# An eight-core transformer layer on Trainium2: the opening, the passage between its halves and its tail in a new order

## The chip, the cores and the metric

The kernel runs on the eight cores of one Trainium2 chip, the same program on each. Every core has its own batch row (2048 tokens of 1024 features, float32); all read the same weights. The time is that of the slowest core, in microseconds of device time.

## The reference

One pre-norm layer without learned norm weights. The scores are taken between the normalised input itself and the keys, without a scale.

```python
def attn(x, W):                       # W: [2048, 1024]
    K, V = split(x @ W.T)             # keys and values, 1024 features each
    attn = softmax(x @ K^T + causal mask)
    return x + attn @ V
def ffn(x, rail_maker, rail_up_proj, w_cproj):
    y = einsum('btri,hrij->bthrj', x as 64 rails of 16, rail_maker)
    z = einsum('bthrj,hrkj->bthrk', y, rail_up_proj)
    return gelu(z) @ w_cproj.T        # 16384 -> 1024
x = x + attn(layernorm(x), W)
x = x + ffn(layernorm(x), ...)
```

## The kernel before

**Tiles.** The 2048 tokens are 16 tiles of 128 (NT = 16); the 1024 features are 8 chunks of 128 (NCH = 8). Matrix operands are bf16, sums are float32 in PSUM, which has eight banks of 512 float32 columns. The semaphores between the five engines are all written out by hand; each engine runs its list strictly in order, and the lists are what the change rewrites.

**Opening.** SyncE loads the x tiles in order (`sync_program`, L171 to L174; tiles 5 and 6 wait for value weight chunks 5 and 6). POOL sets constants and two index tables (L209 to L216), then loads the eight chunks of value weights `wv_bf` (L217, L218). VectorE makes the identity `eye` from the index tables. For each x tile, VectorE takes statistics (`v_norm1`, L716), ScalarE computes 1/std and writes the normalised tile to `xlroll` (L759 to L776), TensorE transposes it (`t_norm_transpose`, eight transposes) and VectorE copies the result to `xl_fm` (`v_norm_out`); tiles 10 to 15 are transposed by DMA instead (L175 to L178). TensorE then makes the values (`t_values`): 16 matmuls a tile, two for each weight chunk. Tiles 0 to 3 advance together, chunk by chunk, in the banks given by `values_at`; tile 3 is in banks 0 and 1. From tile 4 on the tiles run one after another, with the transposes of the next tile between two tiles. The sums are copied to `vt` by ScalarE (`a_values_out`, tiles 0 and 1) and VectorE (`v_values_out`, all others). POOL also scales each x tile for the residual and issues the key weights at tiles 4 to 11 (L224 to L231).

**Keys and scores.** Keys are made in 16 groups of 16 matmuls (`t_keys`): eight for the first 1024 tokens, with the small rail weight products (`t_rail_weights`) among them, and eight for the last 1024 tokens, one behind each of the scores 0 to 7. For row tile q: TensorE makes scores (`t_scores`, banks 0 to 3), VectorE masks and takes the maximum (`v_rowmax`), ScalarE takes the exponentials (`a_exp_rows`), SyncE transposes them by DMA into one of two buffers `PT_of(q)` (L184), TensorE multiplies with the values two tiles later (`t_prob_values`, q - 2), VectorE adds to x and takes statistics (`v_attend`, `v_stats`), ScalarE finishes the norm (`a_norm2`), POOL writes the normalised tile (`g_norm2`) and SyncE transposes it into `xl_fm`. Scores of tile q + 1 wait for the exponentials of tile q.

**Second half.** 64 blocks (NB), each of 256 + 256 tokens by 1024 hidden features, take two products pairs `pi` each. `t_rails` makes the hidden features in four banks, ScalarE applies gelu (`a_gelu_out`), and the output product of a pair is done as seven products of 4 matmuls (`t_p1` to `t_p7`) on sums and differences: of the hidden features (S1 to S4, VectorE) and of the weights `wlo`, `whi` (T1 to T4, POOL; T2 and T4 of the first unit on VectorE). VectorE drains each product (`v_drain`, L676) into `x_t` or into the shared part `U`; the first half of a pair is loaded back into bank 3 by ScalarE (`a_first_half`, L825) so that p2 adds to it, and copied out again (`a_first_half_out`). TensorE's order in a pair is p1, p5, p7, p6, p3, p2, p4, with rails between. A Gelu and an Ln or Exp need different tables on ScalarE.

**Tail.** In the last unit POOL adds `U` to three halves of each pair of tiles (L264 to L272), and SyncE stores whole tiles; for the last pair VectorE does two of the sums (L661, L663), in front of its last two drains.

Of the kernel before, what the change touches and what calls it, by code (L numbers as in the profile page):

```python
# [6 lines left out]
F32 = mybir.dt.float32  # L7
# [14 lines left out]
def build_nc():  # L22
# [37 lines left out]
    warm = sb("warm", [128, 1], F32, 67488)  # L60
# [7 lines left out]
    PT_hi = [sb("PT_hia", [128, 16, 128], BF16, 80384), sb("PT_hib", [128, 16, 128], BF16, 207360)]  # L68
    abA = sb("abA", [128, NCH, 4, 128], BF16, 84480)
# [79 lines left out]
    def PT_of(q):  # L149
        return PT_lo[q % 2] if q < 8 else PT_hi[q % 2]  # L150
# [19 lines left out]
    def sync_program(e):  # L170
        for q in range(NT):  # L171
            if 5 <= q <= 6:
                e.wait_ge(d_wv[q], 16)
            e.dma_start(out=x_t[:, q, :], in_=x_h[q * 128:(q + 1) * 128, :]).then_inc(d_x[q], 16)  # L174
# [16 lines left out]
        for tt in range(8):  # L191
            if tt < 7:
                e.wait_ge(g_fin, 2 * tt + 2)
                e.dma_start(out=y_h[(tt + 8) * 128:(tt + 9) * 128, :], in_=x_t[:, tt + 8, :]).then_inc(d_y, 16)
                e.wait_ge(a_out, 8 * (NU - 1) + tt + 1)
                e.dma_start(out=y_h[tt * 128:(tt + 1) * 128, :], in_=x_t[:, tt, :]).then_inc(d_y, 16)
        e.wait_ge(g_fin, 15)
        e.dma_start(out=y_h[1920:2048, 512:1024], in_=x_t[:, 15, 512:1024]).then_inc(d_y, 16)
        e.wait_ge(a_out, 8 * NU)
        e.wait_ge(v_cpe, 48 * NU - 1)  # L200
        e.dma_start(out=y_h[896:1024, :], in_=x_t[:, 7, :]).then_inc(d_y, 16)
        e.wait_ge(v_cpe, 48 * NU)
        e.dma_start(out=y_h[1920:2048, 0:512], in_=x_t[:, 15, 0:512]).then_inc(d_y, 16)
        e.wait_ge(d_y, 17 * 16)
        e.nop()

    def gpsimd_program(e):
        e.memset(ceps[:], EPS)  # L209
# [7 lines left out]
        for c in range(NCH):  # L217
# [17 lines left out]
        for q in range(NT):  # L235
# [672 lines left out]
```

## Time and profile before

| | |
|---|---|
| runs shown | 1104.48, 1106.11, 1130.44 us |
| median | 1106.11 us |
| the profiled execution | 1106.55 us, slowest core's span 1105.0 us |
| spans of the eight cores | 1100.5 to 1105.0 us |
| TensorE busy | 1072.7 us, 97% of the span |
| VectorE, ScalarE, POOL busy | 785.9, 470.6, 437.7 us |
| bytes moved by DMA | 67.98 MB |

The time is the device time of one execution; the span is what lies between the first and the last instruction of the slowest core, and the profile is of that execution. Busy shares are of the span. TensorE's matmuls overlap, so that a row's time for a few of them is a little more than their spacing.

### The profile page before, as it was taken

How to read it: one execution, taken by the hardware profiler on the slowest of the kernel's cores; microseconds unless marked ns; L12 is line 12 of the kernel's file. 1: busy time of each engine (PE TensorE's matmuls, PEld its weight loads, DVE VectorE, ACT ScalarE, POOL GpSimd, SP SyncE). 2: the span in 40 equal slices, each digit the busy share in tenths (PEclk: the TensorE clock that was granted, in tenths of full speed). 3: DMA queues.
4: the chain of work that ended last, by engine and by line, in shares of the span. 5: the costliest groups of instructions: out<-in, count | busy, mean ns of one | idle time of the engine just before them, and what ended most of it. 6: DMA issues, size and time to landing. Idle time of an engine off the chain costs nothing.

```text
span 1105.0 us, 17455 instructions; the slowest of 8 cores (1100.5 to 1105.0 us)
## 1 busy us (share of the span) xinstructions
PE 1072.7 (97%) x5312; PEld 465.6 (42%) x5312; DVE 785.9 (71%) x1213; ACT 470.6 (43%) x607; POOL 437.7 (40%) x460
## 2 busy tenths in 40 slices
PE   4899999998999999999999999999999999999997
PEld 2444444443444444444444444444444444444443
DVE  3660345536887878778887877787878878887786
ACT  4443332124544444444444444444444444444442
POOL 4320011127343443526162626343443526162655
PEclk9999999999999999999999999999999999999999
DMA  9965023476532415050505051332415050505025
GB/s 197 232 86 77 12 41 61 72 107 97 80 39 38 58 21 77 1 78 1 77 1 77 3 74 20 58 39 40 57 21 76 2 77 1 77 1 77 1 114 191
DMA packets 67015, 67.98 MB, mean 62 GB/s; under 512 B 44016, under 2 KB 44016, under 8 KB 66672
## 3 DMA queue, kind: packets, MB, share of 16 engines
q0 software_dynamic: 21024, 39.86, 25.4%
q1 hardware_dynamic: 45904, 27.01, 10.0%
q8 instruction: 49, 0.80, 0.3%
q14 instruction: 38, 0.31, 0.1%
HBM read 88.08 MB, written 8.39 MB: 87 GB/s over the span
## 4 chain that ended last, share of the span: by engine, by line
PE 92%; DMA 3%; DVE 2%; issue 1%; ACT 1%; DVEq 0%; POOL 0%; ACTq 0%; SPq 0%; POOLq 0%
PE PS L511 71%; PE PS L452 5%; PE PS L479 4%; PE PS L426 4%; PE PS L503 4%; PE PS L437 3%; DMA abB<-abp 1%; DMA PT_hib<-P_hi 1%; DMA xl_fm<-xlroll 1%; PE PS L412 0%; ACT xlroll L776 0%; DVE bnst L721 0%; DVE bnst L722 0%; DMA x_t<-x 0%; DVE negmax L742 0%
## 5 line engine op out<-in xcount | busy, mean ns | idle before, releaser
L676 DVE TENSOR_TENSOR x_t<-PS,x_t 128x512 f32<-128x512 f32 x640 | 438.2, 686 | 169.7 <-PE PS L511 167.3
L868 ACT ACTIVATE h<-PS 128x2048 bf16<-128x2048 f32 x128 | 240.3, 1877 | 192.9 <-PE PS L503 192.9
L511 PE MATMUL PS<-T,h 128*128 128x512 bf16 x1024 | 264.3, 381 | 0.1
L301 POOL TENSOR_TENSOR T<-wlo 128x512 bf16<-128x512 bf16 x64 | 71.9, 1147 | 301.8 <-DVE S L714 301.8
L301 POOL TENSOR_TENSOR T<-whi,T 128x512 bf16<-128x512 bf16 x120 | 138.8, 1189 | 57.5 <-DVE S L714 55.4
L829 ACT COPY x_t<-PS 128x512 f32<-128x512 f32 x128 | 74.8, 584 | 186.8 <-PE PS L511 186.8
L511 PEld LDWEIGHTS PS<-T,h 128*128 128x128 bf16 x1024 | 95.2, 98 | 121.3 <-issue 16.6
L511 PE MATMUL PS<-whi,h 128*128 128x512 bf16 x512 | 132.0, 380 | 2.1 <-ACT PS L825 2.1
L511 PE MATMUL PS<-wlo,h 128*128 128x512 bf16 x512 | 132.3, 381 | 0.0
L511 PE MATMUL PS<-T,S 128*128 128x512 bf16 x512 | 131.4, 379 | 0.7 <-DVE x_t L676 0.7
L511 PE MATMUL PS<-whi,S 128*128 128x512 bf16 x512 | 131.3, 379 | 0.2
L511 PE MATMUL PS<-wlo,S 128*128 128x512 bf16 x512 | 131.4, 379 | 0.0
L825 ACT COPY PS<-x_t 128x512 f32<-128x512 f32 x128 | 75.8, 592 | 73.3 <-DVE x_t L676 73.3
L676 DVE TENSOR_TENSOR U<-PS,U 128x512 f32<-128x512 f32 x120 | 81.3, 678 | 0.2 <-PE PS L511 0.2
L301 POOL TENSOR_TENSOR wlo<-whi,wlo 128x512 bf16<-128x512 bf16 x64 | 77.5, 1240 | 2.4 <-POOL T L301 0.4
L511 PEld LDWEIGHTS PS<-wlo,h 128*128 128x128 bf16 x512 | 50.3, 98 | 61.1 <-issue 1.7
L511 PEld LDWEIGHTS PS<-T,S 128*128 128x128 bf16 x512 | 50.0, 98 | 61.4 <-issue 1.2
L511 PEld LDWEIGHTS PS<-wlo,S 128*128 128x128 bf16 x512 | 50.0, 98 | 60.4 <-issue 0.2
L511 PEld LDWEIGHTS PS<-whi,S 128*128 128x128 bf16 x512 | 48.7, 98 | 63.1 <-issue 10.4
L284 POOL TENSOR_SCALAR xlroll<-x_t,rstd,nmr 128x1024 bf16<-128x1024 f32 x15 | 18.3, 1217 | 140.8 <-ACT nmr L860 140.8
L511 PEld LDWEIGHTS PS<-whi,h 128*128 128x128 bf16 x512 | 44.9, 98 | 62.4 <-issue 17.0
L452 PE MATMUL PS<-kf,xl_fm 128*128 128x512 bf16 (+3 forms) x320 | 61.4, 347 | 1.6 <-ACT kf L837 1.0
(83 smaller groups left out, 921.4 us busy)
## 6 DMA issues: line engine op xcount, KB each, us to landing
wlo<-wcT POOLq DMA_DIRECT2D x64, 256.0 KB, 7.9
whi<-wcT POOLq DMA_DIRECT2D x64, 256.0 KB, 12.1
x_t<-x SPq DMA_DIRECT2D x16, 512.0 KB, 11.3
y<-x_t SPq DMA_DIRECT2D x15, 512.0 KB, 3.5
wv_bf<-wvT POOLq DMA_DIRECT2D x8, 256.0 KB, 16.2
wk_bf<-wkT POOLq DMA_DIRECT2D x8, 256.0 KB, 5.7
abA<-abp POOLq DMA_DIRECT2D x1, 1024.0 KB, 10.0
abB<-abp POOLq DMA_DIRECT2D x1, 1024.0 KB, 16.3
```

Source lines behind the costliest of these rows:

```text
L284: e.tensor_scalar(out=xl2(q), in0=x_t[:, q, :], scalar1=rstd[:, q:q + 1], scalar2=nmr[:, q:q + 1], op0=ALU.mult, op1=ALU.add).then_inc(g_x ...
L301: i = e.tensor_tensor(out=out[:, z, :], in0=a[:, z, :], in1=b[:, z, :], op=ALU.subtract)
L426: i = e.matmul(PS[:, po + eh * 512: po + eh * 512 + 512], xl_fm[:, c, qt * 128:(qt + 1) * 128], wv_bf[:, c, eh * 512:(eh + 1) * 512], star ...
L437: i = e.matmul(bank(bk + kbb), wk_bf[:, c, j * 128:(j + 1) * 128], xl_fm[:, c, t0:t0 + 512], start=(c == 0), stop=(c == NCH - 1))
L452: i = e.matmul(PS[:, kb * 512: kb * 512 + wdt], xl_fm[:, c, q * 128:(q + 1) * 128], kf[:, c, kb * 512: kb * 512 + wdt], start=(c == 0), st ...
L479: i = e.matmul(bank(4 + 2 * (q % 2) + eh), PT_of(q)[:, kt, :], vt[:, kt, eh * 512:(eh + 1) * 512], start=(kt == 0), stop=(kt == q))
L503: i = e.matmul(bank(bk + zi).rearrange("p (s t) -> p s t", s=2), railw[r0:r0 + 32, cc, hh, :], rows[r0:r0 + 32], start=True, stop=True)
L511: i = e.matmul(bank(bk), A[:, z, j * 128:(j + 1) * 128], B[:, z, :], start=(first and z == 0), stop=(z == 3), skip_group_check=True)
L676: e.tensor_tensor(out=acc, in0=bank(bk), in1=acc, op=ALU.add).then_inc(v_cpe, 1)
L825: e.copy(out=bank(3), in_=x_t[:, pi % 8, 0:512]).then_inc(a_pre, 1)
L829: e.copy(out=x_t[:, pi % 8, 0:512], in_=bank(3)).then_inc(a_out, 1)
L868: e.activation(out=h[Bk % 2][:, R % 2, :, :, :].rearrange("p z s t -> p z (s t)"), in_=bank(bk, 4).rearrange("p (z k) -> p z k", k=512), f ...
```

## The change

- POOL issues value weight chunks 0 and 1 before the constants. x tiles 3 to 6 each wait for chunk 0, 2, 4 and 6.
- TensorE first runs 64 matmuls on the identity into bank 7 (`t_busy`), and 20 more between its first two groups of transposes. They give no result. The values of tiles 0 to 3 follow a new order by hand, by chunks as they arrive, and from tile 4 on the next tile's transposes stand in the middle of a tile's values. VectorE's opening list is reordered; ScalarE takes out the values of tiles 0, 1, 2, 4, 5 and 6, VectorE those of 3 and 7 to 15.
- The first group of the second half of the keys, `t_keys(e, 1, 0, 4)`, goes to bank 4 ahead of the first scores; groups 1 to 7 follow scores 0 to 6.
- Row tile 15's transposed exponentials get a buffer `PT_last`.
- ScalarE loads tables by dummy activations (`a_table`) ahead of the first gelus. Gelu 0 comes before norm 13, norm 15 behind gelu 3. POOL does T1 before norm 12 and T3 before norm 13. VectorE's `v_attend` of tile 15 stands behind the first drain and its statistics behind the last drain of pair 0.
- The last pair is p1, p5, p6, p7, p2, p3, p4. In the last unit, each sum with `U` is made when its operands are there, and stored in halves; for the last pair POOL does two sums and VectorE one, before its last two drains.

The diff, cut to its core:

```diff
     def sync_program(e):
         for q in range(NT):
-            if 5 <= q <= 6:
-                e.wait_ge(d_wv[q], 16)
+            if 3 <= q <= 6:
+                e.wait_ge(d_wv[2 * (q - 3)], 16)
...
-                if q >= 2:
+                if q == 15:
+                    e.wait_ge(d_pt[1], of_tile(13))
+                elif q >= 2:
                     e.wait_ge(p_pv, q - 1)
...
     def gpsimd_program(e):
+        for c in range(2):
+            e.dma_start(out=wv_bf[:, c, :], in_=wvT_h[c * 128:(c + 1) * 128, :]).then_inc(d_wv[c], 16)
...
-            g_norm2(e, q)
-            if q == 12:
                 g_T1(e, 0)
             if q == 13:
                 g_T3(e, 0)
+            g_norm2(e, q)
...
+            e.wait_ge(v_cpe, 6 * pi + 4)
+            g_add_U(e, x_t[:, tt + 8, 512:1024], tt)
+            e.wait_ge(v_cpe, 6 * pi + 5)
+            g_add_U(e, x_t[:, tt, 512:1024], tt)
             e.wait_ge(v_cpe, 6 * pi + 6)
...
+            g_add_U(e, x_t[:, tt + 8, 0:512], tt)
+        e.wait_ge(v_cpe, 6 * (8 * NU - 1) + 3)
+        g_add_U(e, x_t[:, 7, 512:1024], 7)
+        g_add_U(e, x_t[:, 15, 0:512], 7)
...
     def tensor_program(e):
         e.wait_ge(v_eye, 1)
...
+        t_busy(e, 64)
+        t_norm_transpose(e, 0, 0)
+        t_busy(e, 20)
+        t_norm_transpose(e, 1, 1)
+        t_values(e, 0, 0, 1)
+        t_values(e, 1, 0, 1)
+        t_values(e, 0, 1, 2)
+        t_values(e, 1, 1, 2)
+        t_norm_transpose(e, 2, 0)
...
+        for c in range(5, 7):
+            for qt in range(3):
+                t_values(e, qt, c, c + 1)
+        t_values(e, 3, 0, 4)
+        t_values(e, 0, 7, 8)
+        t_values(e, 1, 7, 8)
+        t_values(e, 3, 4, 7)
+        t_values(e, 2, 7, 8)
         e.wait_ge(a_ve, 1)
         t_norm_transpose(e, 4, 2)
+        t_values(e, 3, 7, 8)
...
+            t_values(e, q, 0, 4)
+            if q == 4:
+                t_norm_transpose(e, 5, 3)
+            elif q < NP - 1:
+                if q == 5:
                     e.wait_ge(v_ve, 1)
...
+                t_norm_transpose(e, q + 1, (q + 1) % 2)
+            t_values(e, q, 4, NCH)
...
+        t_keys(e, 1, 0, 4)
         for q in range(NT + 2):
...
+            if q < NCH - 1:
+                e.wait_ge(a_ke, NCH + q + 1 if q else NCH)
+                t_keys(e, 1, q + 1, 2)
...
+    def t_busy(e, n):
+        for _ in range(n):
+            e.matmul(PS[:, 7 * 512:7 * 512 + 128], eye[:], eye[:], start=True, stop=True)
...
                 v_drain(e, pi, 1, 0, x_t[:, tt, 0:512])
+                if pi == 0:
+                    v_attend(e, NT - 1)
...
+        pi = 8 * NU - 1
+        v_drain(e, pi, 1, 0, x_t[:, 7, 0:512])
+        v_drain(e, pi, 2, 1, x_t[:, 15, 512:1024])
+        v_drain(e, pi, 3, 0, U[:, 7, :])
+        e.wait_ge(v_cpe, 6 * pi + 2)
+        v_drain(e, pi, 4, 2, x_t[:, 15, 512:1024])
+        e.wait_ge(v_cpe, 6 * pi + 4)
+        e.tensor_tensor(out=x_t[:, 15, 512:1024], in0=x_t[:, 15, 512:1024], in1=U[:, 7, :],
+                        op=ALU.add).then_inc(v_u, 1)
+        e.wait_ge(g_fin, 22)
+        v_drain(e, pi, 6, 1, x_t[:, 7, 512:1024])
+        e.wait_ge(g_fin, 23)
+        v_drain(e, pi, 7, 2, x_t[:, 15, 0:512])
...
+        a_table(e, AF.Gelu, 1)
+        a_gelu_out(e, 0, 0)
         a_norm2(e, NT - 3)
...
+        a_table(e, AF.Gelu, 2)
         a_gelu_out(e, 1, 0)
+        a_table(e, AF.Ln, 3)
         a_norm2(e, NT - 2)
...
+        a_table(e, AF.Gelu, 4)
         for Bk in range(NB):
             if Bk == 0:
                 a_first_half(e, 0)
                 a_gelu_out(e, 2, 4)
                 a_first_half_out(e, 0)
+                a_first_half(e, 1)
                 a_gelu_out(e, 3, 4)
...
+                a_norm2(e, NT - 1)
+                a_first_half_out(e, 1)
+                a_table(e, AF.Gelu, 5)
+                continue
...
+    def a_table(e, func, i):
+        e.activation(out=warm[:, i:i + 1], in_=cone[:], func=func)
```

## Rows read from the trace of the kernel before

**Rows 1.** Head of the page.
```profile
span 1105.0 us, 17455 instructions; the slowest of 8 cores (1100.5 to 1105.0 us)
```
**Rows 2.** Timeline of TensorE, opening: start us, us, engine, line, operation, tiles, count [idle before].
```profile
15.78 4.87 PE L426 MATMUL PS<-wv_bf,xl_fm 128*128 128x512 bf16 x12
...
22.04 11.38 PE L426 MATMUL PS<-wv_bf,xl_fm 128*128 128x512 bf16 x52 [0.94 <-DVE xl_fm L729]
...
39.38 0.61 PE L412 MATMUL PS<-eye,xlroll 128*128 128x128 bf16 x8 [1.82 <-ACT xlroll L776]
...
83.83 17.43 PE L437 MATMUL PS<-xl_fm,wk_bf 128*128 128x512 bf16 x80
```
**Rows 3.** Waits of TensorE, whole span: us in total, times, longest us.
```profile
PE PS L412 <- ACT xlroll L776: 16.4, 5, 8.9
```
**Rows 4.** The value weights' tile view: duration ns min/median/max, first and last start us.
```profile
L218 POOL DMA_DIRECT2D wv_bf<-wvT x8: 553/582/702, 1.7 to 5.5; - x8
...
DMA to landing us min/median/max: 9.5/16.2/20.3
```
**Rows 5.** The same view of the x tiles, from 0 to 35 us.
```profile
L174 SPq DMA_DIRECT2D x_t<-x x16: 327/460/809, 1.1 to 30.3; - x16
...
DMA to landing us min/median/max: 3.6/11.3/17.5
```
**Rows 6.** Timeline of ScalarE, opening.
```profile
6.47 0.20 ACT L760 ACTIVATE tmpln<-mv 128x1 f32<-128x1 f32 x1 [3.63 <-DVE mv L724]
...
8.68 0.19 ACT L778 ACTIVATE t1s<-rstd 128x1 f32<-128x1 f32 x1
...
32.22 1.93 ACT L833 CAST vt<-PS 128x1024 bf16<-128x1024 f32 x2 [6.19 <-PE PS L426]
```
**Rows 7.** Timeline of VectorE, opening.
```profile
49.69 1.20 DVE L735 CAST vt<-PS 128x1024 bf16<-128x1024 f32 x1
```
**Rows 8.** Timeline of TensorE, keys and scores.
```profile
114.72 0.61 PE L452 MATMUL PS<-kf,xl_fm 128*128 128x128 bf16 x8 [1.03 <-ACT kf L837]
...
165.29 2.75 PE L479 MATMUL PS<-vt,PT_lob 128*128 128x512 bf16 x12
```
**Rows 9.** Timeline of ScalarE, row tile 7.
```profile
163.83 1.12 ACT L849 ACTIVATE P_lo<-PS,negmax 128x1024 bf16<-128x1024 f32 x1 [5.46 <-DVE negmax L742]
```
**Rows 10.** Timeline of TensorE, from attention to the first pairs.
```profile
256.25 0.40 PE L503 MATMUL PS<-xl_fm,abA 32*128 32x512 bf16 x4 [0.73 <-ACT h L868]
...
267.27 1.02 PE L511 MATMUL PS<-T,S 128*128 128x512 bf16 x4 [0.73 <-DVE x_t L676]
...
271.69 1.02 PE L511 MATMUL PS<-whi,h 128*128 128x512 bf16 x4 [2.09 <-ACT PS L825]
...
274.16 1.91 PE L511 MATMUL PS<-wlo,h 128*128 128x512 bf16 x4
```
**Rows 11.** Windows: us, busy of PE, PEld, DVE, ACT, POOL, PEclk, DMA share, GB/s.
```profile
250.00:300.00 50.00, 46.21 (x219) 18.92 (x218) 37.14 (x58) 24.05 (x31) 24.53 (x24) 0.97 0.62 95
```
**Rows 12.** Timeline of ScalarE at the first pair.
```profile
271.46 1.28 ACT L868 ACT_TABLE_LOAD   x1
272.75 1.88 ACT L868 ACTIVATE h<-PS 128x2048 bf16<-128x2048 f32 x1
```
**Rows 13.** Timeline of SyncE's queue, last transposed exponentials.
```profile
248.70 5.94 SPq L184 DMA_TRANSPOSE PT_hib<-P_hi  x1
```
**Rows 14.** Timeline of VectorE before the first pair.
```profile
255.14 1.39 DVE L681 TENSOR_TENSOR T<-whi,T 128x2048 bf16<-128x2048 bf16 x1 [3.29 <-DMA whi<-wcT]
...
264.17 0.69 DVE L714 TENSOR_TENSOR S<-h,S 128x1024 bf16<-128x1024 bf16 x1 [0.17 <-DVE S L705]
```
**Rows 15.** Timeline of VectorE, tail.
```profile
1099.67 1.29 DVE L676 TENSOR_TENSOR x_t<-PS,x_t 128x512 f32<-128x512 f32 x2 [0.17 <-DVE x_t L663]
```
**Rows 16.** Timeline of TensorE, tail.
```profile
1097.63 1.03 PE L511 MATMUL PS<-T,h 128*128 128x512 bf16 x4
```
**Rows 17.** The output's tile view, from 1095 us.
```profile
DMA to landing us min/median/max: 2.9/3.7/4.2
```
**Rows 18.** Windows, tail.
```profile
1102.00:1104.00 2.00, 0.00 (x0) 0.00 (x0) 0.00 (x0) 0.00 (x0) 0.00 (x0) 0.52 0.95 335
```

More of the change, by code:

```diff
@@ L216, in gpsimd_program @@
                allow_small_or_imprecise_dtypes=True).then_inc(g_iota, 1)
-        for c in range(NCH):
+        for c in range(2, NCH):
             e.dma_start(out=wv_bf[:, c, :], in_=wvT_h[c * 128:(c + 1) * 128, :]).then_inc(d_wv[c], 16)
@@ L395, in tensor_program @@
                 t_p5(e, Bk, j)
+                if Bk == NB - 1 and j == 1:
+                    t_p6(e, Bk, j)
+                    t_p7(e, Bk, j)
+                    t_p2(e, Bk, j)
+                    t_p3(e, Bk, j)
+                    t_p4(e, Bk, j)
+                    break
                 if Bk == 0 and j == 1:
@@ L419, in t_norm_transpose, with t_values @@
         t_transpose(e, bk, xlroll[:, q % 4, :], p_lnT)
-    def t_values(e, qt, c):
+    def t_values(e, qt, c0, c1):
         po = values_at(qt)
-        if qt < 4 and c == 0:
+        if qt < 4 and c0 == 0:
             e.wait_ge(v_lnTe, qt + 1)
-        for eh in range(2):
-            i = e.matmul(PS[:, po + eh * 512: po + eh * 512 + 512],
-                         xl_fm[:, c, qt * 128:(qt + 1) * 128],
-                         wv_bf[:, c, eh * 512:(eh + 1) * 512],
-                         start=(c == 0), stop=(c == NCH - 1))
-        if c == NCH - 1:
+        for c in range(c0, c1):
+            if qt == 0:
+                e.wait_ge(d_wv[c], 16)
+            for eh in range(2):
+                i = e.matmul(PS[:, po + eh * 512: po + eh * 512 + 512],
+                             xl_fm[:, c, qt * 128:(qt + 1) * 128],
+                             wv_bf[:, c, eh * 512:(eh + 1) * 512],
+                             start=(c == 0), stop=(c == NCH - 1))
+        if c1 == NCH:
             i.then_inc(p_vmm, 1)
+    def t_busy(e, n):
+        for _ in range(n):
+            e.matmul(PS[:, 7 * 512:7 * 512 + 128], eye[:], eye[:], start=True, stop=True)
     def t_keys(e, th, j, bk):
@@ L595, in vector_program @@
         v_norm_out(e, 1, 1)
+        v_norm_out(e, 2, 0)
         v_norm1(e, 3)
[L597 removed]
+        v_norm1(e, 4)
         v_norm_out(e, 3, 1)
[L599 removed]
+        v_norm1(e, 5)
         v_norm_out(e, 4, 2)
[L601 removed]
+        v_norm1(e, 6)
+        v_norm_out(e, 5, 3)
         v_values_out(e, 3)
[L603 to L612 removed]
+        v_norm1(e, 7)
+        v_norm_out(e, 6, 0)
+        v_norm1(e, 8)
+        v_norm1(e, 9)
+        v_norm_out(e, 7, 1)
+        v_norm1(e, 10)
+        v_norm1(e, 11)
+        v_norm_out(e, 8, 0)
+        v_norm1(e, 12)
+        v_values_out(e, 7)
+        v_norm_out(e, 9, 1)
+        for q in range(8, NT):
+            if q < 11:
+                v_norm1(e, q + 5)
             v_values_out(e, q)
         e.wait_ge(g_mask, 1)
[L615 removed]
+        for q in range(NT + 1):
             if q < NT:
```

135 lines of the change are left out of this document (52 added, 83 removed).

## The prediction

> **What bounds the kernel now.** I read the page's header first: the slowest core spans 1105.0 us and the eight lie within 4.5 us [rows 1], so what all cores do sets the time. The profiled execution took 1106.55 us, so 1.55 us lie around the span; the median of the three runs shown, 1106.11, is 0.44 below it. TensorE works almost without a break, and the products of the second half (L511) run back to back on it, which the change leaves alone except for the first and the last pair. What can be won is the time in which TensorE waits or runs slowly, and the TensorE timeline shows where that is: the opening, a hole before the first scores, the passage from attention to the first pair, and the tail behind the last matmul.
>
> In the opening, 12 value matmuls take 4.87 us, 0.41 us each, and the 52 that follow 11.38 us, 0.22 each [rows 2]. So up to about 20 us the array runs at the lower of its two levels (1.2 GHz, and 2.4 after). Between, it waits 16.4 us in all for the normalised tiles (L776), the first 8.9 us of it before it has done anything [rows 3]. The value stage ends where the keys begin, at 83.83 us. At full rate 28 matmuls more take 6.05 us more (80 in 17.43 against 52 in 11.38), 0.216 each, so a tile's 16 take 3.45 us; eight transposes take 0.61, of which 0.16 runs beside what follows (52 at 0.216 are 11.23 of the 11.38), so 0.45 [rows 2]; 16 tiles and ten groups of transposes are 59.7 us, so 24 us of the first 84 are not such work.
>
> **The opening.** Its floor is the transfers. The value weights are issued from 1.7 to 5.5 us and land 9.5 to 20.3 us after their issue, the first at about 11.2 and the last at about 25.8 [rows 4]. The changed kernel issues the first two chunks ahead of the constants, and holds x tiles 3 to 6 back, each until a weight chunk is in. Two issues cost POOL 2 x 0.58 us [rows 4], so the identity matrix and the first table load come 1.2 us later: covered, as ScalarE has nothing to do before 6.47 us [rows 6]. If that cover were gone it would cost its 1.2 us.
>
> The bytes up to tile 6 are the same in both kernels, so I take the last chunk at 22.5 to 25.5 us, and x tiles 3 to 6 at about 15, 18, 22 and 26 us: a tile takes at least 3.6 us from issue to landing [rows 5], and each is issued only when its chunk lands. Tiles 0 to 2 can use only what has landed, 6 matmuls (1.3 us) for each chunk of about 1.8 us, so TensorE is short of work until the last chunk. The 64 small matmuls on the identity run from about 3 us to at most 10 at 0.107 us each (the slow 4.87 us for 12 of 512 columns gives 0.10 for 128) and bring the clock up before the values begin; they lie in time that was idle.
>
> Behind chunk 6 stand tile 3 and the last chunk of tiles 0 to 2: about 26 matmuls and eight transposes, 6 us, part of it ahead of chunk 7. Tile 4 can then start its values at 28.6 to 31.5 us; I take 29.5. From there the question is whether the feeders hold the pace of TensorE, 3.9 us a tile with transposes. ScalarE's norm chain is 2.4 us a tile (6.47 to 8.87), and it now has six value copies of about 0.97 us each among the tiles up to 9 [rows 6]: 3.4 us a tile, just under the pace. Laid out in order: tile 5 is normalised at about 30.3 and wanted at 31.3, tile 6 at 33.9 and wanted at 34.8, tile 9 at 43.6 and wanted at 46.5. VectorE's statistics, transpose copy and value copy (the last 1.20 us [rows 7]) already run at this pace today and grow by nothing. Tiles 10 to 15 go by DMA transposes, issued from 47.3 us on, the first wanted at 52.4; the second, between the last key weights, may be up to 1 us late.
> So the stage ends at 29.5 + 12 x 3.45 + 5 x 0.45 + 0.5 = 73.7 us against 83.83: **10.1 us gained**, with 7.0 and 12.0 as bounds (start of tile 4 by 2 us later or 1 us sooner, waits of 0 to 1.5).
> The SP queue is moved by this too: with x tiles 3 to 6 late, x tile 15, now in at 47.8 us (30.3 + 17.5) [rows 5], is needed by VectorE only at 52. The load of the rail weights waits for the end of the values and moves along with it, so nothing is won or lost there.
>
> **The key group ahead of the first scores.** TensorE waits 1.03 us for the last key copy at 114.72 [rows 8]; a group of 16 matmuls fills that. The group is then missing between scores 7 and 8. What scores 8 wait for is the exponentials of row tile 7, which end at 164.95 [rows 9]; without keys, TensorE would be through scores 7 and the 12 matmuls that begin at 165.29 [rows 8] 3.45 us sooner, at 164.4. So 0.7 us of wait come back. **0.4 us gained**, bounds 0 and 1.0.
>
> **From attention to the first pair.** Now: 0.73 us wait for the first gelu, 0.73 for a drain (L676) at 267.27, 2.09 for ScalarE's copy at 271.69, and then 4 matmuls in 1.91 us instead of 1.02 [rows 10]: the granted clock is 0.97 over 250 to 300 us [rows 11], which is 1.5 us lost to the lower level behind those waits.
> - Gelu's table (1.28 us [rows 12]) is fetched before tile 13's norm, so the second rails no longer wait: 0.7 gained.
> - The last transposed probabilities get a buffer of their own. Their issue at 248.70 [rows 13] waited for the product of tile 13; it now follows the exponentials, 1.2 us sooner. TensorE would reach it at 255.8 and it lands at about 255.6: 0.3 gained.
> - VectorE's chain T2, T4, attend, statistics, four sums begins when whi lands (3.29 us of waiting, 255.14) and ends at 264.86 [rows 14]. It is not shortened. The drain of the first product now stands ahead of attend(15), at 265.0 instead of behind it, so the third product of the new order waits 0.5 instead of 0.7 us on a stage that is 1 us ahead. It is what is late next.
> - ScalarE's copy (L825) comes 2 us after the drain at present because two norms stand before it. Norm 15 and its table go behind it; it runs at 265.8 and nothing waits: 2.1 gained. With those waits gone I expect no fall of the clock: 1.5 gained.
> - Against it: norm 15 now needs two more table loads between the two pairs (2 x 1.28, and 0.2 for each dummy). By then ScalarE has gelu 3, norm 15, a copy out and a load in a row, so that gelu 4 ends 0.8 us after TensorE wants to write its banks again (rails 5), and the third product of pair 1 waits 0.4 us for its drain behind the moved statistics: 1.2 lost. On POOL, whi's differences (T3) now precede norm 13, whose rows are not wanted before the rails of block 4; that costs nothing, and would cost 6 us if they were.
> These parts add up to 3.4; followed instruction by instruction, the first product of pair 2 comes 3.8 us sooner than now, of which 0.2 is the drain and the rest rounding of waits that overlap. I take **3.8 gained**, bounds 1.0 and 5.0.
> Each table load is 1.28 us here, and gelu follows at once [rows 12]. The Trainium skill, "ScalarE: Activation LUTs", What ACT_TABLE_LOAD costs, puts a drain of 1.38 us beside the load; the row shows none. By the page, the two loads between the pairs would cost 2.8 us more.
>
> **The tail.** Two sums of VectorE stand before its last two drains, which end at 1100.96 [rows 15], 2.3 us behind the last matmul (1098.66 [rows 16]); then 2.9 to 4.2 us to landing [rows 17]. DMA still moves 335 GB/s from 1102 to 1104 [rows 18], because full tiles are stored late. The new order puts the sums on POOL and one on VectorE while TensorE is still at products 5 to 7, and stores halves. POOL needs 1.3 to 1.7 us for each of its two, from 1096.3: the last drain ends at about 1100.1, 0.85 sooner, and less is queued ahead of its store. The third product waits about 0.15 for its drain. **1.2 gained**, bounds 0.3 and 2.5.
>
> **The sum** is 10.1 + 0.4 + 3.8 + 1.2 = 15.5 us: 1106.55 - 15.5 = 1091.05, that is 1091.0 us.
>
> **Rivals.**
> - *The feeders don't hold the pace.* ScalarE has only 1 us in hand at tiles 5 and 6, and one x tile that is 2 us late puts every later one off. For it: a copy waits for a tile's end ahead of the next norm. Tile 4 or 5 at 5 us later gives 1096.
> - *The tables take the wait over.* Two more loads and dummies behind gelu 3, plus whatever a switch costs beyond 1.28 us; with 2.5 us more at rails 5 the time is 1093.5. Against it: the row of the load shows no such cost [rows 12]. The drain of the Trainium skill, "ScalarE: Activation LUTs", What ACT_TABLE_LOAD costs, would do just this.
> - *The clock isn't brought up, or falls again while chunks are scarce.* The array is busy for 1.3 of each 1.8 us there. At the lower level tiles 0 to 3 take 13.8 us more, of which some 3 lie in waits: 1101. It ends slower than before if the lower level lasts to the end of tile 5, 6.9 us more and with a second fall at the first pair: 1109. It decides at about 15 us of added time. Against it: a wait of 1.82 us before 39.38 left the transposes behind it at 0.61 us, full rate [rows 2].
> - *Better than forecast:* tile 4 at 28, no wait at rails 5, the full tail: 1086 or less.
>
> **Chances.** Forecast 0.57, feeders 0.20, tables 0.12, clock 0.06 (half of it above the time before), better 0.05. The range 1087 to 1098 holds the first three and leaves out the last two, some 0.15. About 2%, 22 us, is what a measurement of this kernel can tell from no change: below 1084 is 0.05, within 0.92, above 1128 is 0.03.
>
> **What would show it.** Values 0 at full rate (12 in 2.6 us); the first matmul on keys at 73 to 75 us; no TensorE wait at the first scores and one of 0.7 at scores 8; the copy L825 right behind the first drain, no clock fall near 270; a wait at rails 5; the last drain 1.5 us behind the last matmul. It is wrong if tile 4 starts after 32 us, if TensorE waits for L776 beyond tile 4, or if T2 starts later than 12.5 us behind scores 15.

## The result, and the profile after

The changed kernel takes 1098.14 us (median of six runs, 1097.43 to 1099.92): 0.9941 times the kernel before beside it, interval 0.9926 to 0.9956. Its median is then 1104.9, so that the change gains 6.8 us where 15.5 were forecast; the time lies 0.14 us above the range. The profiled execution's slowest core spans 1097.8 us. Between fixed places of the program, worked out from the traces of all eight cores (mean; in brackets lowest and highest):

```
us                                    before                after                 gained  forecast
start to first values of tile 4       35.2 (34.1-35.8)      34.4 (33.1-37.3)       0.8     -
tile 4 to the keys                    47.7 (47.5-48.6)      44.7 (43.7-47.9)       3.0     -
start of the keys                     82.9 (81.6-83.8)      79.1 (77.6-81.8)       3.8     10.1
keys to first product                179.3 (179.2-180.0)   178.4 (178.0-179.1)     0.9  }  0.4+3.8
first product to pair 2               17.1 (16.5-18.2)      13.8 (13.5-14.7)       3.3  }
pair 2 to last matmul                816.6 (816.4-816.7)   818.8 (818.1-819.2)    -2.2     0
last matmul to end                     6.7 (6.3-7.1)         5.0 (4.8-5.1)         1.7     1.2
```

The gains and the loss add up to 7.5, in the mean of the cores of one execution each. Two terms miss: the opening, and a stretch that was left out of the sum. "Last matmul" is its start.

The head of the page after, then TensorE's timeline of the opening on its slowest core, core 2 (columns as in [rows 2]):

```profile
span 1097.8 us, 17671 instructions; the slowest of 8 cores (1093.2 to 1097.8 us)
```
```profile
16.26 2.72 PE L464 MATMUL PS<-wv_bf,xl_fm 128*128 128x512 bf16 x6 [3.11 <-DVE xl_fm L789]
...
19.59 5.15 PE L464 MATMUL PS<-wv_bf,xl_fm 128*128 128x512 bf16 x22
24.71 0.61 PE L446 MATMUL PS<-eye,xlroll 128*128 128x128 bf16 x8
25.16 7.24 PE L464 MATMUL PS<-wv_bf,xl_fm 128*128 128x512 bf16 x32
...
33.90 1.89 PE L464 MATMUL PS<-wv_bf,xl_fm 128*128 128x512 bf16 x8 [0.62 <-DVE xl_fm L789]
...
59.40 22.57 PE L464 MATMUL PS<-wv_bf,xl_fm 128*128 128x512 bf16 x96 [2.39 <-DMA xl_fm<-xlroll]
81.80 2.54 PE L480 MATMUL PS<-xl_fm,wk_bf 128*128 128x512 bf16 x11
```

The 16.4 us of waits for the normalised tiles [rows 3] are down to 0.3 on this core, but other waits have come: 3.11 us for VectorE's copy of tile 1, which stands in its list behind the statistics of tile 2, and 2.39 us for tile 10, which goes by DMA transposes. Each comes with a fall of the clock, as the windows of this core show (columns as in [rows 11]):

```profile
10.00:20.00 10.00, 6.56 (x58) 4.07 (x56) 2.91 (x6) 4.00 (x11) 2.50 (x3) 0.83 1.04 187
20.00:30.00 10.00, 9.91 (x51) 4.34 (x50) 5.53 (x11) 4.25 (x12) 2.25 (x2) 1.00 0.74 179
...
58.00:66.00 8.00, 6.60 (x23) 2.66 (x24) 2.94 (x5) 5.06 (x14) 3.64 (x4) 0.79 1.24 168
...
250.00:300.00 50.00, 48.64 (x238) 20.32 (x237) 43.10 (x61) 28.84 (x40) 26.02 (x23) 1.00 0.48 82
1094.80:1096.80 2.00, 0.00 (x0) 0.00 (x0) 0.00 (x0) 0.00 (x0) 0.00 (x0) 1.00 0.95 353
```

On six of the other cores (all but core 6, which is like core 2) the hole of the opening is another one: tile 3. Cores 4 and 5, the same timeline:

```profile
16.70 3.86 PE L464 MATMUL PS<-wv_bf,xl_fm 128*128 128x512 bf16 x16
...
24.58 0.61 PE L446 MATMUL PS<-eye,xlroll 128*128 128x128 bf16 x8 [2.29 <-ACT xlroll L836]
25.03 7.07 PE L464 MATMUL PS<-wv_bf,xl_fm 128*128 128x512 bf16 x32
...
33.60 1.89 PE L464 MATMUL PS<-wv_bf,xl_fm 128*128 128x512 bf16 x8 [0.62 <-DVE xl_fm L789]
```
```profile
25.46 1.01 PE L446 MATMUL PS<-eye,xlroll 128*128 128x128 bf16 x8 [4.12 <-ACT xlroll L836]
26.26 9.52 PE L464 MATMUL PS<-wv_bf,xl_fm 128*128 128x512 bf16 x32
```

From tile 3's transposes to tile 4's values it is 9.0 us (24.58 to 33.60) of work without a wait but the last 0.62, so tile 4 starts 9.0 us after the normalised tile 3 has come, and on core 5 the wait of 4.12 us also ends with the array at its lower level (1.01 us for eight transposes instead of 0.61) until 31. The value weights' view, in the place of [rows 4], shows the first chunk 1.2 us quicker and the last 2.3 us slower from issue to landing:

```profile
DMA to landing us min/median/max: 8.3/15.3/22.6
```

At the first scores no wait is left ([rows 8] had 1.03), and scores 8 wait for row tile 7's exponentials. Then the passage to the pairs, on TensorE, which answers to [rows 10]:

```profile
165.01 1.35 PE L495 MATMUL PS<-kf,xl_fm 128*128 128x512 bf16 x7 [0.70 <-ACT P_lo L924]
...
262.43 1.03 PE L555 MATMUL PS<-T,S 128*128 128x512 bf16 x4
264.00 0.40 PE L547 MATMUL PS<-xl_fm,abA 32*128 32x512 bf16 x4 [0.55 <-DVE x_t L811]
...
279.39 1.02 PE L555 MATMUL PS<-whi,h 128*128 128x512 bf16 x4 [0.20 <-ACT PS L900]
...
298.18 1.02 PE L555 MATMUL PS<-whi,S 128*128 128x512 bf16 x4 [0.49 <-DVE x_t L736]
...
311.64 1.02 PE L555 MATMUL PS<-whi,S 128*128 128x512 bf16 x4 [0.34 <-DVE x_t L736]
...
1092.21 1.03 PE L555 MATMUL PS<-T,h 128*128 128x512 bf16 x4
```

The 2.09 us for ScalarE's copy and the slow matmuls behind it are gone; the granted clock is 1.00 over 250 to 300 us where it was 0.97. That fall, near 272 us, was there on cores 3, 6 and 7 before, and on none after. New are the waits at 298 and 311. ScalarE's, POOL's and VectorE's timelines show the tables and what stands behind those waits:

```profile
257.77 1.28 ACT L893 ACT_TABLE_LOAD   x1
259.06 0.20 ACT L893 ACTIVATE warm<-cone 128x1 f32<-128x1 f32 x1
262.07 0.59 ACT L900 COPY PS<-x_t 128x512 f32<-128x512 f32 x1 [2.80 <-DVE x_t L736]
```
```profile
275.20 1.75 POOL L295 TENSOR_SCALAR xl<-x_t,rstd,nmr 128x1024 bf16<-128x1024 f32 x1 [15.22 <-ACT nmr L935]
276.89 2.21 POOL L301 DMA_DIRECT2D wlo<-wcT  x4
...
289.53 4.94 POOL L312 TENSOR_TENSOR T<-wlo 128x512 bf16<-128x512 bf16 x4 [8.32 <-DMA wlo<-wcT]
```
```profile
282.86 0.68 DVE L758 TENSOR_TENSOR h<-h 128x1024 bf16<-128x1024 bf16 x1
...
295.81 1.62 DVE L758 TENSOR_TENSOR h<-h 128x1024 bf16<-128x1024 bf16 x1
...
1093.84 0.69 DVE L736 TENSOR_TENSOR x_t<-PS,x_t 128x512 f32<-128x512 f32 x1 [0.30 <-POOL x_t L287]
```

The same sum of VectorE takes 1.62 us while POOL works and 0.68 while it waits. The last drain ends at 1094.53, 1.3 us behind the last matmul ([rows 15, 16]: 2.3), and from there to the end it is 3.3 us instead of 4.0. The stores are as dense as they were: from 3 to 1 us ahead of the end they move 353 GB/s ([rows 18]: 335).

### The profile page after: what moved, and what is told of

Its sections match the earlier page's. It is cut to its first block, busy times and chain, and to the rows that moved or that the text cites. A ratio compares the mean times of both kernels' runs of the same rounds, so it can differ in the third digit from the quotient of the medians.

```text
span 1097.8 us, 17671 instructions; the slowest of 8 cores (1093.2 to 1097.8 us)
## 1 busy us (share of the span) xinstructions
PE 1078.9 (98%) x5396; PEld 471.4 (43%) x5396; DVE 785.9 (72%) x1208; ACT 478.7 (44%) x620; POOL 438.9 (40%) x461
## 4 chain that ended last, share of the span: by engine, by line
PE 94%; DMA 2%; issue 1%; DVE 1%; ACT 1%; POOLq 0%; POOL 0%; SPq 0%; DVEq 0%; ACTq 0%
PE PS L555 71%; PE PS L495 5%; PE PS L480 5%; PE PS L523 5%; PE PS L464 4%; PE PS L547 4%; DMA x_t<-x 1%; DMA xl_fm<-xlroll 1%; DVE negmax L802 0%; PE PS L446 0%; DVE x_t L736 0%; ACT vt L908 0%; PE PS L510 0%; POOLq L947 0%; ACT xlroll L836 0%
## 5 line engine op out<-in xcount | busy, mean ns | idle before, releaser
L555 PEld LDWEIGHTS PS<-whi,S 128*128 128x128 bf16 x512 | 48.4, 97 | 65.5 <-issue 13.4
L464 PE MATMUL PS<-wv_bf,xl_fm 128*128 128x512 bf16 x256 | 60.5, 393 | 6.2 <-DVE xl_fm L789 3.7
## 6 DMA issues: line engine op xcount, KB each, us to landing
x_t<-x SPq DMA_DIRECT2D x16, 512.0 KB, 10.5
```

What stands on the lines that cost most here:

```text
L464: i = e.matmul(PS[:, po + eh * 512: po + eh * 512 + 512], xl_fm[:, c, qt * 128:(qt + 1) * 128], wv_bf[:, c, eh * 512:(eh + 1) * 512], star ...
L555: i = e.matmul(bank(bk), A[:, z, j * 128:(j + 1) * 128], B[:, z, :], start=(first and z == 0), stop=(z == 3), skip_group_check=True)
```

## The experiments

Line numbers are those of the changed kernel, and each diff is against it, if nothing else is said. All ratios are to the kernel before, run beside.

**The opening alone, the rest alone.** The first kernel is that of before with the new opening (all lists up to tile 15 of the values); the second has everything but that.

```diff
 e1: before + x tiles 3-6 held, chunks 0 and 1 first, t_busy, new value order, new VectorE and ScalarE lists up to tile 15
 e2: before + key group, PT_last, a_table, first pairs, last pair and last sums
```

> The kernel before with the new opening alone. Theory A (the opening gives little because the last weight chunk and the held x tiles land late: keys begin at 79.1 us in the mean of the cores instead of 82.9): 3 to 4.5 us less than the kernel before, and the first pair and the tail as before. Rival B (the opening gives the 8 to 10 us that were forecast and the rest of the change takes them back): 7 us less or more.

> The changed kernel with the opening of before. Theory A: keys begin at 82 to 84 us, attention 1, first pair 3 to 4, tail 1.7 better, the first units of the second half 1.5 to 2.4 us worse: 3.5 to 5 us less than before. Rival B: no gain, or a loss, of the rest.

The opening alone: 1103.34 us against 1104.82, 0.9988 (0.9978 to 0.9998). The rest alone: 1101.23, 0.9961 (0.9937 to 0.9984). In the mean spans of the profiled executions they gain 2.9 and 4.9 us, together 7.8, against 7.6 for the whole change. The opening alone gains less than the 3 to 4.5 us that I expected: its keys start 4.4 us sooner, but attention, the second half and the tail give back 0.4, 0.8 and 0.3. With the opening alone the old hole at the first pair is there, slow level behind it included (core 4):

```profile
268.97 1.58 PE L537 MATMUL PS<-whi,h 128*128 128x512 bf16 x4 [2.10 <-ACT PS L861]
270.35 1.91 PE L537 MATMUL PS<-T,h 128*128 128x512 bf16 x4
```

So the rest is worth 4.9 us, losses in the second half included, where 5.4 were forecast, and most of the shortfall is in the opening.

**x tiles 3 and 4 as before the change.** This undoes the holding back.

```diff
-            if 3 <= q <= 6:
-                e.wait_ge(d_wv[2 * (q - 3)], 16)
+            if 5 <= q <= 6:
+                e.wait_ge(d_wv[q], 16)
```

> The changed kernel, but x tiles are held as before (only tiles 5 and 6, for chunks 5 and 6). Theory A (holding x tile 3 until chunk 0 is in puts it behind all the queued weights: it lands at 20 us instead of 14, and tile 5, freed at chunk 4, takes its share from the last chunks, 27.8 instead of 25.8): x tile 3 lands at about 14, chunk 7 at about 26, tile 4 starts 1.5 to 2.5 us sooner than in the changed kernel, time 1 to 2 us less. Rival (the early chunks are what TensorE needs): chunks 0 to 2 land 2 to 3 us later, TensorE idles there, the clock falls, time the same or 1 to 2 us more.

1099.98 us, 0.9949 (0.9932 to 0.9965): as a time, no different, where I expected 1 to 2 us less. But x tile 3 lands at 15.0 to 15.7 us instead of 19.4 to 21.1, and tile 4 starts at 32.5 us on the mean, 1.9 sooner. The mean span falls from 1095.0 to 1093.7 (1094.2 in a second trace of the changed kernel). What hides it are cores 3 and 6, on which tile 10 is late: their keys start at 81.3 and 83.6 us. The waits of TensorE on core 6, the slowest (us in total, times, longest):

```profile
PE PS L464 <- DMA xl_fm<-xlroll: 5.1, 1, 5.1
```

**Without the identity matmuls.**

```diff
-        t_busy(e, 64)
         t_norm_transpose(e, 0, 0)
-        t_busy(e, 20)
```

> The changed kernel without the 84 matmuls on the identity. If they are worth what the change means by them, the first values run at the lower clock for 4 us or so and the time is 1 to 2 us more. If the opening is bound by landings, the first values hide in waits and the time is within 0.5 us. If the 84 matmuls cost time further on (units 7, 10 and 12 are 0.2 to 0.35 us longer than before in all cores), that goes away with them.

1100.38 us, 0.9963 (0.9950 to 0.9976). The keys start at 79.2 us on the mean, as with them (79.1). They bring the clock up (on core 7, without them, the first eight transposes take 1.01 us):

```profile
10.09 1.01 PE L444 MATMUL PS<-eye,xlroll 128*128 128x128 bf16 x8 [10.09 <-ACT xlroll L834]
```

The changed kernel was then measured once more, on another chip:

> The changed kernel itself, as the base of this call. Theory: 7 to 8 us less than before, keys at 79 us in the mean of the cores. The same 84 identity matmuls that the kernel without them lacked: if those are worth 1 to 2 us, the ratio here is lower than 0.9963 by 0.001 to 0.002; if the chips differ, it is not.

1098.82 us, 0.9941 (0.9929 to 0.9954). That is lower than without the identity matmuls by 0.0022, which is what I had named as the sign that they are worth 1 to 2 us. Against it stand the keys, which start at the same place, and two intervals that just overlap, from different chips. So their worth stays open between nothing and 2 us.

**Key weights later.** If the key weights' transfers keep x tiles 12 to 15 waiting, they should come later: two chunks at each of the tiles 12 to 15 (e6), or 7 to 10 (e9).

```diff
-            if 4 <= q < 4 + NCH:
-                c = q - 4
-                e.dma_start(out=wk_bf[:, c, :], ...).then_inc(d_wk, 16)
+            if q >= 12:
+                for c in (2 * q - 24, 2 * q - 23):
+                    e.dma_start(out=wk_bf[:, c, :], ...).then_inc(d_wk, 16)
```

> The changed kernel with the key weights issued two at a time at tiles 12 to 15 instead of one at each of tiles 4 to 11. Theory A (five key weight chunks take their share from x tiles 7 to 15, so that tile 15 lands at 50 to 55 us instead of 48, and the DMA transposes of tile 10 stand behind it in the same queue): x tile 15 lands at 48 us or sooner, the transposes of tile 10 land 2 to 4 us sooner, no core waits for them and no clock falls near 60 us, slowest core 2 to 4 us less, mean of the cores 0.5 to 1 less. Rival (the key weights then land late or disturb the transposes): keys wait for weights past 77 us, time the same or up to 3 us more.

> The changed kernel with the key weights issued two at a time at tiles 7 to 10 (about 43 to 53 us), between the early (30 to 56) and the late (54 to 62) issue tried before. Theory A (key weights take from x tiles 7 to 15, and may not meet the DMA transposes either): x tile 15 at 48 to 51 us instead of 52 to 55, key weights in by 66, no core waits over 1 us for the first transposed tile, no clock fall near 60 us, slowest core 1094 to 1096, time 1 to 3 us less than the changed kernel. Rival (any weights issued after 43 us meet the transposes issued from 52 us and hold both up): transposes of tiles 12 to 15 land past 68 us and the keys begin past 80 us in all cores.

Both are worse: 1108.8 us, 1.0030 (1.0018 to 1.0043), and 1107.39, 1.0025 (1.0015 to 1.0035). x tile 15 is in 6 us sooner, as planned, yet the keys start at 88.7 and 84.9 us on the mean. The DMA transposes of tiles 10 to 15 now meet the weights. Core 7 of e6 and core 0 of e9, TensorE:

```profile
77.63 12.46 PE L464 MATMUL PS<-wv_bf,xl_fm 128*128 128x512 bf16 x48 [10.04 <-DMA xl_fm<-xlroll]
```
```profile
65.15 22.41 PE L464 MATMUL PS<-wv_bf,xl_fm 128*128 128x512 bf16 x94 [8.15 <-DMA xl_fm<-xlroll]
```

**Key weights behind all transposes.** To see what a transpose takes with no weights in flight.

```diff
+        e.wait_ge(d_l1[15], 16)
+        for c in range(NCH):
+            e.dma_start(out=wk_bf[:, c, :], ...).then_inc(d_wk, 16)
```

> The key weights are issued only when tile 15's DMA transposes have landed, so that no plain load is in flight beside the transposes but the last x tiles. Theory (the two kinds hold each other up): tile 10's transposes, which took 7 to 13 us from issue to landing where key weights or x tiles were in flight, still meet x 14 and 15, but tiles 12 to 15 land 3 to 5 us after their issue, and all by about 66 us; no wait for tiles 12 to 15 on any core. The key weights then come at 70 to 78 us, and the keys start at 80 to 84 us with the clock low for some of them: 1100 to 1104 us. Rival (the transposes are slow by themselves, whatever is beside them): tiles 12 to 15 still take 7 us or more each from issue, land at 70 to 80 us, and the keys start after 86 us.

From issue to landing of the six tiles' DMA transposes (min, median, max us; the tile view of `xl_fm` from 48 us on), in order: this kernel (core 0), the changed one (core 2), e9 (core 0), e6 (core 7):

```profile
DMA to landing us min/median/max: 3.0/3.1/5.0
```
```profile
DMA to landing us min/median/max: 3.8/6.9/7.3
```
```profile
DMA to landing us min/median/max: 3.3/7.6/12.9
```
```profile
DMA to landing us min/median/max: 3.1/9.8/18.1
```

The more key weights are in flight, the longer: 3.1, 6.9, 7.6, 9.8 us in the median of these cores. Over all eight cores of each run it is 3.1, 5.5, 5.8 and 8.0, and 3.3 in the kernel before, in which the transposes come later. Within e6 the same shows on core 7: three transposes issued before the weights land after 3.4, 3.1 and 6.1 us, the three behind them after 18.1, 16.9 and 13.4. So transposes by DMA land later beside plain loads, and that is what the slowest cores wait for near 59 us. That the loads are held up in turn is not shown. As a kernel it is bad all the same, 1108.28 us, 1.0008 (0.9999 to 1.0018), 4 us above what I had expected: the eight chunks, issued from 68.4 to 72.1 us, take 3.8 to 13.1 us each, and TensorE waits for the last one, which is in at 85.2:

```profile
85.36 4.85 PE L480 MATMUL PS<-xl_fm,wk_bf 128*128 128x512 bf16 x11 [6.48 <-DMA wk_bf<-wkT]
```

**Unit 1's weights ahead of the first unit's work on POOL.** On POOL the loads of the next unit's `wlo` and `whi` stand behind norm 15, now at 276.89 us.

```diff
             g_norm2(e, q)
+            if q == 15:            # in front of g_norm2(e, 15)
+                e.wait_ge(p_pv, NT)
+                g_load_wlo(e, 1)
+                g_load_whi(e, 1)
...
-            if b == 0:
-                if u == 1: ...
+            if b == 0 and u > 1:
```

> The changed kernel with the weight loads of unit 1 issued on POOL ahead of the last norm tile instead of behind it. Theory A (those loads, now 15 us later relative to pair 2 than needed, put POOL's T1 to T4 across VectorE's sums S1 and S2, which then take 1.5 us instead of 0.7, and TensorE waits in pairs 5 and 7): the first eight pairs take 1.0 to 1.2 us less and the sums S1 are back at 0.7 us; pair 2's 0.5 us (rails 5 behind two table loads) stays. Rival (the sums are slow for another reason): the first unit as in the changed kernel.

1098.11 us, 0.9940 (0.9927 to 0.9952): the time is the same, since cores 1 and 3 lose the gain near 59 us. In the second half it does what was expected: pairs 5 and 7 are back at their length on every core, and the stretch from pair 2 to the last matmul is 817.9 on the mean instead of 818.8. Core 3:

```profile
260.07 2.21 POOL L302 DMA_DIRECT2D wlo<-wcT  x4 [0.32 <-issue]
...
286.52 4.50 POOL L313 TENSOR_TENSOR T<-wlo 128x512 bf16<-128x512 bf16 x4 [9.80 <-DVE S L775]
```

**Edits joined, with the key weights later.** e10 is e3 with e7; e8 has the late key weights of e6 besides, e11 those of e9; e12 is e11 with VectorE's copy of tile 1 put ahead of the statistics of tile 2.

```diff
 e12:
-        v_norm1(e, 2)
         v_norm_out(e, 1, 1)
+        v_norm1(e, 2)
```

> The changed kernel with x tiles held as before, key weights late and unit 1's loads first. If the three causes are separate, the mean of the cores falls by 2 (tile 4) + 1 (waits for transposes) + 1.1 (first unit), to about 1091, and the time to 1092 to 1095. If transfers bound the value stage as a whole, tile 4 starts sooner but the keys begin no earlier than 78 us, and only the first unit's 1.1 us is won.

> The changed kernel with x tiles held as before and unit 1's loads first. Theory: tile 4 at 32.6 us instead of 34.5 in the mean, first unit 1 us less; but x tile 15 stays at 52 to 55 us, so that one or two cores wait for the transposes and lose the clock near 59 us: mean of the cores about 1092.5, slowest still 1096 to 1098, time 0.5 to 1.5 us less than the changed kernel.

> Both together: x tiles held as before, key weights two at a time at tiles 7 to 10, unit 1's loads first. Theory A: keys begin at 75 to 77 us in all cores, first unit 1 us less, time 1092 to 1095. Rival (transfers meet the transposes): no better than the version with the weights at tiles 4 to 11.

> The version with all three, and VectorE copies out tile 1's transposes ahead of tile 2's statistics. Theory (the copy stands behind a wait for x tile 2, lands 11.5 to 13.8 us, and TensorE waits up to 3.1 us for it near 13 us, after which the clock falls in four or five cores): that wait goes, fewer cores fall between 13 and 20 us. As the last chunk lands at 25.8 us all the same, tile 4 starts at most 0.5 us sooner and the time changes by 0 to 1 us.

e10: 1099.48 us, 0.9950 (0.9932 to 0.9967), mean span 1093.0; I expected 0.5 to 1.5 us less than the changed kernel, and that isn't seen in the time. With the key weights moved it is slower each time: e8 1105.94, 1.0007 (0.9998 to 1.0016); e11 1106.69, 1.0011 (1.0001 to 1.0020); e12 1107.24, 1.0012 (0.9999 to 1.0024). e12 was to take away VectorE's late copy (the 3.11 us before 16.26) and its fall of the clock. The wait for the copy goes down, to 0.5 us on every core from 0.8 to 1.9 in e11, but waits for the normalised tiles grow instead (2.3 to 3.5 us a core, from 0.5 to 2.0), the clock falls on four cores between 17 and 23 us, and tile 4 starts at 33.1 us on the mean, not sooner than in e11 (32.8). In that setting the order is worth nothing.

**Tiles 10 and 11 transposed by TensorE.** The collision is taken away with the key weights where they are.

```diff
-    NP = 10
+    NP = 12
...
         (VectorE, behind the value copy of tile q)
+            if 10 <= q + 1 < NP:
+                v_norm_out(e, q + 1, (q + 1) % 2)
```

> Tiles 10 and 11 of x are transposed by TensorE as tiles 0 to 9 are, and only tiles 12 to 15 by DMA; nothing else is changed. Theory (what holds the slowest cores in the opening is the DMA transposes, whose first one meets the loads of x 14, 15 and of the key weights): each moved tile costs TensorE some 0.45 us of eight transposes, 0.9 us in all, and nothing waits near 59 us for tile 10 any more; the granted clock no longer falls between 58 and 66 us on any core, and the keys start at 77 to 79.5 us on all of them, the slowest core's span coming from 1097 down to 1094 to 1096 and the time to 1095 to 1097. Rival (the bandwidth of all that is loaded sets the keys' start, whichever way the tiles are transposed): the same keys at 78 to 82 us with the waits at tile 12 or at the key weights in place of tile 10, and a time of 1098 to 1100.

1099.00 us, 0.9923 (0.9909 to 0.9938). The time is 2 us above what I expected, on a chip on which the kernel before took 1107.5 instead of 1105. No core waits near 59 us, and from tile 4 to the keys all eight take 44.9 us (before the edit 43.7 to 47.9). On core 2 (the clock in the window is 1.00 where it was 0.79):

```profile
58.84 19.16 PE L464 MATMUL PS<-wv_bf,xl_fm 128*128 128x512 bf16 x88
```
```profile
58.00:66.00 8.00, 8.00 (x45) 3.88 (x44) 4.30 (x6) 4.14 (x14) 3.60 (x3) 1.00 1.12 139
```

Core 5 takes its place at 81.9 us, which waits for tile 3 and has the clock at 0.72 over 20 to 32 us. That is the other hole.

**Both holes closed, and the loads first.** e14 is e13 with the edits of e3 and e7.

> As the kernel with tiles 10 and 11 transposed by TensorE, with two more edits: x tiles 3 and 4 are no longer held for weight chunks, as before the change, and the weights of unit 1 are loaded ahead of the first unit's work on GpSimd. Theory (the three are independent: x tiles 3 and 4 earlier by some 4 us bring tile 4's values 1.9 us forward on the mean, the loads are worth 0.7 to 1.1 us in the first unit, and the transposes on TensorE keep the slowest core with the others): keys at 76 to 78.5 us on all cores, the slowest core's span at 1091 to 1094, a time of 1093 to 1096. Rival (whatever arrives earlier is given back at the next thing that is late, the key weights or tile 12's transpose): time of 1097 to 1099, keys at 78 to 81 us.

1096.68 us, 0.9903 (0.9888 to 0.9918), which doesn't meet the changed kernel's 0.9926 to 0.9956, though each was measured beside the kernel before on a chip of its own. Spans 1090.5 to 1094.0, the keys at 76.4 to 79.7 us. On core 3 tile 3 is not waited for, and tile 4 starts at 31.51:

```profile
17.75 4.91 PE L465 MATMUL PS<-wv_bf,xl_fm 128*128 128x512 bf16 x22 [1.08 <-DMA wv_bf<-wvT]
22.49 0.61 PE L447 MATMUL PS<-eye,xlroll 128*128 128x128 bf16 x8
22.94 7.07 PE L465 MATMUL PS<-wv_bf,xl_fm 128*128 128x512 bf16 x32
```

By these ratios it beats both kernels, the changed one by 0.4%. The time is 0.7 us above what I expected. Five cores still lose the clock for 3.4 us between 14.7 and 22.9 us, cores 0 to 3 for 5 us more in the second half (last section), and the kernel before was 2 us slower on this chip; which of these it is was not tested.

**No DMA transpose in the opening.** e15 is e14 with `NP = 16`.

> As the last one, but all sixteen tiles are transposed by TensorE and the opening has no DMA transpose at all. Theory (transposes by DMA and plain transfers hold each other up): with none of them, x 13 to 15 and the key weights land 3 us or more earlier than in the changed kernel, no core waits or loses its clock between 55 and 80 us, and TensorE pays six tiles of transposes, some 2.7 us; the keys start at 77 to 79 us on all eight cores, within 1 us of each other, and the time is 1094 to 1097. Rival (the six DMA transposes were hidden work that TensorE now does itself, and nothing was lost to them on most cores): keys at 80 to 82 us on all cores and a time of 1098 to 1101.

1099.42 us, 0.9930 (0.9918 to 0.9943). From tile 4 to the keys it is 46.7 us on the mean against 44.9: 1.8 us for four tiles, the 0.45 a tile of the prediction. Nothing comes back for it: x tile 15 lands at 53.2 us on the mean, no sooner than in the changed kernel (52.2), so that the expectation of earlier loads missed. Two tiles are enough, and the other four are better hidden in DMA.

## Why the prediction was wrong

**The opening is the term that failed: 3.8 us for 10.1.** The step is "I take the last chunk at 22.5 to 25.5 us, and x tiles 3 to 6 at about 15, 18, 22 and 26 us", with the 6 us of work put behind it. Tile 4 starts at 33.1 to 37.3 us, past the 32 us that the prediction named as a sign of being wrong. The signals of landing of all cores have x tile 3 at 19.4 to 21.1, tile 4 at 23.5 to 24.5, 5 at 27.0 to 28.1, 6 at 29.1 to 31.6, and the last chunk at 26.8 to 28.4. I had given a held tile the least time from issue to landing, 3.6 us [rows 5]; tile 3 took 8.8 to 10.5, issued with the seven other weight chunks in flight. In e3, issued at 2.4 us, it is in at 15.0 to 15.7. The argument "the bytes up to tile 6 are the same" fixes when tile 6 is in, not tile 3. And TensorE's list has all of the chunks 5 to 7 behind tile 3's transposes, 9.0 us and not the 6 that I counted. On core 4 the normalised tile 3 comes at 24.6, 4.4 us behind its x tile, and 24.6 + 9.0 is 33.6, against my 29.5. Of the 4.9 us by which tile 4 is late on the mean (34.4), the hold accounts for the 1.9 that e3 gives back. The other 3 are of the list: on core 3 of e14 nothing waits for tile 3, whose transposes follow chunk 4's work at 22.49, and tile 4 still starts 9.0 us behind them, at 31.51. No run tried another order of the list there. The rival *the feeders don't hold the pace* has a line for tile 4 at 5 us later, 1096; the size is its, but not its cause, which was ScalarE's copies ahead of the next norm.

**From tile 4 on the pace was right.** 44.2 us were forecast to the keys, 43.7 to 45.2 were taken on seven cores. On core 2 they were 47.9: I had put the second DMA transposes "up to 1 us late", and the first came 2.39 late, with 1.7 us of clock behind it. ScalarE and VectorE held the pace, as laid out. The identity matmuls do what I said of the clock: they "bring the clock up before the values begin". Whether that is worth anything e4 leaves open.

**The key group: right.** No wait at the first scores, 0.70 at scores 8, as forecast.

**Attention to the first pair: right in size, in part by luck.** With the key group 4.2 us were forecast and 0.9 + 3.3 measured. But 1.5 of the 4.2 were for the fall of the clock, which I had read on core 7 and which only three cores had. The five cores without it gain 3.6 us from the keys to pair 2, where the other terms say 2.7; the three with it gain 5.3 to 5.7. The copy stands right behind the drain and the clock stays up. Rails 2 wait 0.55 for attend(15), which I had put at the third product; pair 2 is 0.54 us longer for my 0.8 at rails 5, in short waits at p6, rails 5 and p2. The table loads cost their 1.28 us, and what follows starts at once (257.77 + 1.28 to 259.06). The Trainium skill, "ScalarE: Activation LUTs", What ACT_TABLE_LOAD costs, adds a drain of 1.38 us; the rows after the change show none either.

**The second half: a term that was missing, 2.2 us.** The prediction said the products were left alone except for the first and last pair. 0.54 is pair 2, which the forecast had counted into the passage. 0.8, in pairs 5 and 7, comes of norm 15 moved behind gelu 3, to which the prediction gave a cost on ScalarE and none on POOL: I checked who waits for the norm's rows and not what stands behind norm 15 in POOL's own list, the issues of the next unit's weights. They go out at 276.89, 3.2 us behind the start of pair 2, T1 to T4 are made while VectorE makes its sums, and these take up to 1.62 us for 0.68. By the Trainium skill, "SBUF — State Buffer", SBUF: two separate sides, an operation of VectorE with two operands in SBUF and one of GpSimd that reads SBUF exclude each other for a whole instruction; the rows agree, 0.68 beside an idle POOL and 1.62 beside a busy one. e7 gave those 0.8 us back. The last 0.8 us lie in the units 7, 10, 12 and 16, longer by 0.17, 0.18, 0.35 and 0.12 us (medians of the cores). They are there with the opening alone (e1) and without the identity matmuls (e4), and not in e2. But they are not there in e13 and e14 either, which have the new opening, and in e15 they stand one unit earlier; so the opening as such is not the cause. Where they stand, the sums of VectorE and POOL run longer: VectorE's take 12.9 and 12.4 us together in units 10 and 12 of core 5, against 11.6 to 11.7 in most other units, and POOL's 19.13 in unit 7 against about 18.95. What shifts the two engines against each other was not found.

**The tail: right in mechanism, 1.7 us for 1.2.** The last drain is 1.3 us behind the last matmul for my 1.5, and the end comes 3.3 us behind that drain instead of 4.0.

## What to carry to other kernels

Where loads are reordered, put a landing time to each one from what is in flight at its issue, not the least time to landing in the trace, and count all the work that stands behind the first item that is late. Don't let DMA transposes share a stretch with bulk loads when an engine waits for them: two tiles given back to TensorE (0.9 us) ended waits that were 2.39 us on the changed kernel's slowest core and 5.1 on that of e3. When an operation moves later on an engine, look at everything behind it in that engine's list, DMA issues above all, up to the next stage.

## What was not expected of the hardware

Transposes by DMA take up to three times as long in a core's median (3.1 to 9.8 us) when weights are loaded beside them. And the granted clock can fall with the array never idle: in e15 cores 0 and 1 fall together at 426 to 434 us, in the middle of a unit. Core 1:

```profile
426.00:434.00 8.00, 8.00 (x36) 3.14 (x34) 5.56 (x9) 2.63 (x4) 0.00 (x0) 0.83 0.85 151
```
```profile
425.19 1.03 PE L556 MATMUL PS<-wlo,S 128*128 128x512 bf16 x4
...
428.11 1.23 PE L556 MATMUL PS<-whi,h 128*128 128x512 bf16 x4
```

Four matmuls start 1.06 us apart (428.11 to 429.17 in the same timeline) instead of 0.87, a level between the two of the opening. By the Trainium skill, "TensorE: Matmul & The Clock Gate", Seeing it yourself, a peak-current limiter takes a whole die to 13/16 of the clock under dense matmuls on three cores, for as long as they last; the level here, 0.87 / 1.06 = 0.82, agrees with that, and the few microseconds on two cores of four do not. Such falls come four times on cores 0 and 1 of e15, whose stretch from pair 2 to the last matmul is about 3.4 us longer than on cores 4 to 7 (818.2 on the mean). They are in the traces of e13, e14 and e16 too, on cores 0 and 1 or 2 and 3, all from the same chip, and in no other trace; they blur comparisons below 0.3%.
